# Four message-passing layers: gathers by full tiles of edges, layer three from four buffers, keys among layer four's tables

## The edit

- Layers one and two gather EC = 806 full tiles, cut every 128 edges of the sorted list. The 832 tiles of one window each are now items: each points at a slot of a ring of 64 tiles (`slot_off`), and two items can use one slot. The records of the full tiles are loaded by one DMA a group, beside the records of each item.
- The falls and totals of destinations are summed in PE's free time in the node stage of layer one, and the rows of the first group are staged before the starts of items are known.
- Layer three loads `counts` through four buffers, of 7, 6, 6 and 6 source windows.
- The joined keys, made on VectorE in layer three before, are made between the tables of layer four; the product of relation matrices moves from the start of layer three to that of layer two's edges.
- Update and normalization are done in two parts, of windows 0 to 13 and 14 to 24, and PE turns the first while VectorE makes the second.

```diff
+PARTS = ((0, 7), (7, 13), (13, 19), (19, 25))
+HALVES = ((0, 2 * WPB), (2 * WPB, NW))
+RING = 64
+TAIL = EC % 16
...
-        block_in = [cut(4 * AC).rearrange("p (q c) -> p q c", q=4) for i in range(2)]
+        block_in = [cut(4 * (end - first) * P).rearrange("p (q c) -> p q c", q=4) for first, end in PARTS]
...
+        def load_rows(sp, g):
+
+            sp.dma_start(recs[:, bass.ds(g.n * G, G), :], records[bass.ds(g.n * (G * P), G * P), :].rearrange("(j p) r -> p j r", p=P)).then_inc(s_rows[g.half], 16)
...
             for k in range(G):
-                sp.dma_start(recs[:, bass.ds(g.n * G + k, 1), :].rearrange("p o r -> p (o r)"),
-                             records[bass.ds(starts[k], P), :]).then_inc(s_recs[g.half], 16)
+                sp.dma_start(item_recs[:, g.half * G + k, :], records[bass.ds(starts[k], P), :]).then_inc(s_recs[g.half], 16)
...
-            with pool.Fori(0, TURNS) as it:
-                for h in range(2):
-                    pool.wait_ge(lay.staged, it * 2 + (h + 1))
+            if k == 0:
+                pool.wait_ge(lay.summed, 1)
+            turns = EC // (RING // G * G)
+            with pool.Fori(0, turns) as it:
+                for q in range(RING // G):
+                    pool.wait_ge(lay.staged, it * (RING // G) + (q + 1))
                     pool.sem_inc(pool_held, 1)
-                    for j in range(G):
-                        pool.indirect_dma_start(ring[:, h, j, 0:D], None, table,
-                                                bass.IndirectOffsetOnAxis(stage_row[h][:, j:j + 1], 0)).then_inc(lay.gathered[h], 16)
+                    gather_group(pool, lay, table, q, G)
+            for n in range(turns * (RING // G), -(-EC // G)):
+                pool.wait_ge(lay.staged, n + 1)
+                gather_group(pool, lay, table, n % (RING // G), min(G, EC - n * G))
...
+                    _, slots = nc.values_load_multi_w_load_instructions(
+                        slot_off[0:1, bass.ds(at, G)], engines=[pe.engine], min_val=0, max_val=(RING - 1) * DW,
+                        skip_runtime_bounds_check_because="slots are below RING")
                     pe.wait_ge(s_weighed, it * 2 + (first + h + 1))
...
-                dve.wait_ge(lay.gathered[g.half], (g.turn + 1) * (16 * G))
+                if many == 0:
+                    last.then_inc(s_weighed, 1)
+                    return
+                dve.wait_ge(lay.gathered[g.half], g.turn * (16 * G) + 16 * many)
                 dve.sem_inc(dve_held, 1)
-                nc.vector.tensor_tensor(ring[:, g.half, :, 0:D], ring[:, g.half, :, 0:D], weight[:, ts].unsqueeze(2).broadcast_to([P, G, D]), ALU.mult).then_inc(s_weighed, 1)
+                weight = recs[:, ts, 2].bitcast(F32)
+                nc.vector.tensor_tensor(slots(g), slots(g), weight.unsqueeze(2).broadcast_to([P, G, D]), ALU.mult).then_inc(s_weighed, 1)
...
-            step(Group(TURNS - 1, 0))
-            step(Group(TURNS - 1, 1), left=0)
+            step(Group(TURNS - 1, 0), many=TAIL)
+            step(Group(TURNS - 1, 1), left=0, many=0)
...
+            steps.wait()
+            dve.sem_inc(s_sizes, 1)
+            dve.wait_ge(s_rows[0], 16)
+            stage_rows(Group(0, 0), 0)
...
-            for k in range(3):
-                if k > 0:
-                    norm_dve(dve, steps, k)
...
+            for k in range(2):
+                table_dve(dve, steps, k)
+                if k == 1:
+                    rel3_dve(dve, steps)
+                edge_dve(dve, steps, k)
+                for half_n in range(2):
+                    update_dve(dve, steps, k, half_n)
+                    norm_dve(dve, steps, k + 1, half_n)
+                    if k == 1:
+                        degrees_dve(dve, steps, half_n)
+            sums2_dve(dve, steps)
```

More of the change, by code:

```diff
@@ L38 @@
 T = 832
-assert T >= EC + NW and T % 32 == 0
+assert T >= EC + NW and T % 32 == 0 and EC // 32 * 32 < EC < EC // 32 * 32 + 32 and EC % 32 < 16
 REC = 4
@@ L317, in gnn_kernel @@
         s_recs = [sem(f"s_recs{i}") for i in range(2)]
+        s_rows = [sem(f"s_rows{i}") for i in range(2)]
         s_clear3 = sem("s_clear3")
@@ L391, in store_table @@
                 sp.dma_start(rows[w], piece(w, width)).then_inc(lay.stored[w % 4], 16)
+                if lay is L[0] and w == 16:
+                    sp.wait_ge(s_sorted, 1)
+                    for h in range(2):
+                        load_rows(sp, Group(0, h))
         def piece(w, width):
@@ L619, in node_pe @@
                 return
+            pe.wait_ge(s_sizes, 1)
+            nc.tensor.matmul(sizes_at(0, 1), falls[:, :], ones[:, 0:1], start=False, stop=False, skip_group_check=True).then_inc(s_tiles, 1)
             for w in range(NW):
@@ L629, in node_pe, with sizes_at @@
                 last.then_inc(lay.made, 1)
-                nc.tensor.matmul(acc[:, acc_at(w):acc_at(w) + D], lhsT, loop_sb[:, :], start=False, stop=False, skip_group_check=True)
+                last = nc.tensor.matmul(acc[:, acc_at(w):acc_at(w) + D], lhsT, loop_sb[:, :], start=False, stop=False, skip_group_check=True)
+            last.then_inc(lay.summed, 1)
+        def sizes_at(i, rows):
+            b = ACC_BANKS - 1 if i == 0 else 0
+            return acc[0:rows, b * BANK + WPB * AW + i:b * BANK + WPB * AW + i + 1]
         def clear_acc():
@@ L720, in dense_pe @@
             pe.wait_ge(s_rel, 1)
-            for n in range(2 * QUADS):
-                g, i = n // 2, n % 2
+            for m in range(4 * QUADS):
+                g, i = m // 4, m % 4
                 many = min(4, NW - 4 * g)
@@ L726, in dense_pe @@
                     pe.wait_ge(s_catT, g - 1)
-                n_win = (SW, NW - SW)[i]
-                for j in range(n_win):
+                if m == 2:
+                    pe.wait_ge(L[2].norm, 2)
+                first, end = PARTS[i]
+                for j in range(first, end):
                     for odd in range(min(2, many)):
                         n_cols = (many + 1 - odd) // 2 * P
-                        last = nc.tensor.matmul(acc[odd * D:(odd + 1) * D, g % 2 * BANK:g % 2 * BANK + n_cols], hd[:, i * SW + j, :], block_in[i][:, odd:many:2, j * P:(j + 1) * P],
-                                                start=(i == 0 and j == 0), stop=(i == 1 and j == n_win - 1))
+                        last = nc.tensor.matmul(acc[odd * D:(odd + 1) * D, g % 2 * BANK:g % 2 * BANK + n_cols], hd[:, j, :], block_in[i][:, odd:many:2, (j - first) * P:(j - first + 1) * P],
+                                                start=(j == 0), stop=(j == NW - 1))
                 last.then_inc(s_block_used, 1)
+                if i % 2 == 0:
+                    continue
+                n = m // 2
                 if n == 1:
@@ L745, in dense_pe, with ends_pe @@
                     edges_pe(pe)
-                if i == 0 and g > 0:
+                if i == 1 and g > 0:
                     combine_pe(pe, g - 1)
[L748 to L752, removed]
-            combine_pe(pe, QUADS - 1)
+            combine_pe(pe, QUADS - 1)
+        def ends_pe(pe):
+            pe.wait_ge(s_keys, 1)
+            for c in range(CHUNK):
+                last = nc.tensor.matmul(bank(0)[:, c:c + 1], ends_f[:, c * P:(c + 1) * P], ident[:, 0:1], start=True, stop=True)
+            last.then_inc(s_keyp, 1)
         def flag_blocks(n):
@@ L809, in keys_dve, with spans_dve, joined_dve @@
                 nc.vector.tensor_copy(first_b[:, cols], bank(c)[:, 0:HALF_T])
[L810 to L815, removed]
+                steps.after(nc.vector.tensor_copy(last_b[:, cols], bank(2 + c)[:, 0:HALF_T]))
+        def spans_dve(dve, steps, i, at):
+            after = steps.after
+            spans = key[:, 1:COLS + 1].rearrange("p (t c) -> p t c", c=2)
+            after(nc.vector.scalar_tensor_tensor(node, winrow[:, :], float(P), at[:, :], ALU.mult, ALU.add))
+            after(nc.vector.tensor_scalar(geq[:, :], at[:, :], MAXLOC, None, ALU.is_lt))
+            after(nc.vector.scalar_tensor_tensor(geq[:, :], at[:, :], 0.0, geq[:, :], ALU.is_ge, ALU.mult))
+            after(nc.vector.scalar_tensor_tensor(spans[:, :, i], node, 1.0, geq[:, :], ALU.add, ALU.mult))
+        def joined_dve(dve, steps):
+            after = steps.after
             after(nc.vector.tensor_tensor(geq[:, :], first_b[:, :], last_b[:, :], ALU.is_equal))
@@ L820, in keys_dve, with ends_dve @@
             after(nc.vector.tensor_tensor(joined[:, 0:COLS + 1], key[:, 1:COLS + 2], key[:, 0:COLS + 1], ALU.is_equal))
+        def ends_dve(dve, steps):
+            after = steps.after
             after(nc.vector.tensor_scalar(run_breaks, joined[:, 0:COLS], FLAG, -FLAG, ALU.mult, ALU.add))
[L822 to L826, removed]
+            after(nc.vector.tensor_tensor(ends_f, joined[:, 1:COLS + 1], key[:, 1:COLS + 1], ALU.mult))
+            after(nc.vector.tensor_tensor(ends_f, key[:, 1:COLS + 1], ends_f, ALU.subtract))
             dve.sem_inc(s_keys, 1)
@@ L932, in edge_dve, with stage @@
```

(99 more changed lines are left out.)

219 lines of the change are left out of this document (123 added, 96 removed).

## The program it belongs to

```python
h = jnp.maximum(_layernorm(x), 0.0)
proj = jnp.einsum('ni,rio->rno', h, weight)                  # 8 relations
m = (proj[edge_type_8, src] + h_bias) * edge_weight1
x = x + segment_sum(m, dst) + h @ loop_weight                # layer one

h = jnp.maximum(_layernorm(x), 0.0)
transformed = jnp.einsum('nd,rdo->nro', h, weight)           # 16 relations
x = x + relu(segment_sum(transformed[src, edge_type_16] * edge_weight1, dst))   # layer two

h = jnp.maximum(_layernorm(x), 0.0)                          # layer three
feat_n = h * rsqrt(out_deg)[:, None]
copy_sum = segment_sum(feat_n[src], dst)
inner_sum = segment_sum(feat_n[src] * feat_n[dst], dst)
x = x + (copy_sum @ weight1 + inner_sum @ weight2) * rsqrt(in_deg)[:, None]

h = jnp.maximum(_layernorm(x), 0.0)                          # layer four: typed attention
a = (kw * qw).sum(-1) * rel_pri / sqrt_d                     # 4 heads, 8 edge types
h = segment_sum(m * softmax_over_dst(a), dst)
x = x + typed_linear(h, Wa, ntype)
```

## Where the time went without the edit

| what | us |
|---|---|
| median of 3 runs | 3824.76 |
| profiled execution, its own time | 3821.74 |
| profiled execution, span | 3819.9 |
| PE matmuls busy | 3037.8 (80%) |
| PE weight loads busy | 2785.4 (73%) |
| VectorE (DVE) busy | 2357.0 (62%) |
| GpSimd (POOL) busy | 2532.3 (66%) |
| ScalarE (ACT) busy | 525.2 (14%) |

### One profiled run, no edit

The page is one execution under the profiler, slowest core; times in us unless marked ns, Lnnn a source line. Parts: engine busy times, 40 slices in busy tenths (PEclk is TensorE's granted clock), DMA queues, the critical chain, the costliest instruction groups (busy, mean ns, idle before and its releaser), DMA issues.

```text
span 3819.9 us, 92254 instructions
## 1 busy us (share of the span) xinstructions
PE 3037.8 (80%) x31706; PEld 2785.4 (73%) x31710; DVE 2357.0 (62%) x4455; ACT 525.2 (14%) x1865; POOL 2532.3 (66%) x2528
## 2 busy tenths in 40 slices
PE   5888888888886777888787786786888888888875
PEld 3788887888875677888787776454777777777765
DVE  8777777777775677777777676344444444444444
ACT  2111112211112112211111211110000000000000
POOL 1777777777772777777777775005777777777761
PEclk8888989999888889888889887797555555555555
DMA  4322223111115211111111113843222222222230
GB/s 127 47 45 46 47 46 64 43 42 43 43 43 134 62 41 46 45 41 41 41 41 42 49 41 59 340 168 127 71 78 71 76 72 77 71 77 71 78 52 23
DMA packets 248188, 264.51 MB, mean 69 GB/s; under 512 B 176784, under 2 KB 177680, under 8 KB 247872
## 3 DMA queue, kind: packets, MB, share of 16 engines
q0 software_dynamic: 80688, 112.24, 14.9%
q1 hardware_dynamic: 155414, 109.43, 9.4%
q10 hardware_dynamic: 12026, 42.13, 2.8%
HBM read 185.79 MB, written 77.77 MB: 69 GB/s over the span
## 4 chain that ended last, share of the span: by engine, by line
POOL 57%; issue 23%; PE 8%; SPq 4%; DVE 3%; DMA 3%; ACT 1%; POOLq 0%; DVEq 0%; ACTq 0%
POOL kvT L585 35%; POOL scratch L1402 21%; SPq L429 3%; PE acc L731 1%; PE work L692 1%; PE acc L1142 1%; PE acc L701 1%; DMA scratch<-counts 1%; DMA table<-evac 1%; DMA kvT<-table,stage_row 1%; PE work L1160 1%; SPq L425 0%; PE work L628 0%; PE acc L1351 0%; POOL split_sums L1407 0%
## 5 line engine op out<-in xcount | busy, mean ns | idle before, releaser
L585 POOL DMA_INDIRECT kvT<-table,stage_row x1664 | 1678.1, 1008 | 624.9 <-issue 528.8
L692 PE MATMUL work<-scratch 128*128 128x128 bf16 x20800 | 1338.1, 230 | 253.0 <-ACT work L523 155.5
L692 PEld LDWEIGHTS work<-scratch 128*128 128x128 bf16 x20800 | 1298.6, 104 | 291.3 <-issue 290.9
L969 DVE TENSOR_SCALAR scratch<-iotas,stage_f 128x1664 bf16<-128x1664 f16 x1664 | 1039.4, 685 | 222.3 <-PE work L692 215.4
L1402 POOL DMA_INDIRECT scratch<-table,stage_row x832 | 834.6, 1003 | 510.6 <-issue 266.7
L701 PE MATMUL acc<-kvT,scratch 128*128 128x65 f32 x3328 | 506.0, 323 | 159.8 <-DVE kvT L976 136.9
L701 PEld LDWEIGHTS acc<-kvT,scratch 128*128 128x128 f32 x3328 | 490.3, 238 | 177.2 <-issue 177.2
L1351 PE MATMUL acc<-kvT,scratch 128*128 128x68 f32 x1664 | 368.7, 423 | 69.2 <-issue 69.2
L1351 PEld LDWEIGHTS acc<-kvT,scratch 128*128 128x128 f32 x1664 | 358.8, 332 | 78.8 <-issue 78.8
L1308 PE MATMUL work<-q_parts,scratch 128*128 x2496 | 323.2, 232 | 77.5 <-issue 72.8
L1308 PEld LDWEIGHTS work<-q_parts,scratch 128*128 128x128 bf16 x2496 | 259.5, 104 | 149.7 <-issue 93.3
(11 more groups left out here) (261 smaller groups left out, 1341.3 us busy)
## 6 DMA issues: line engine op xcount, KB each, us to landing
kvT<-table,stage_row POOLq DMA_INDIRECT x1664
scratch<-locals_t SPq DMA_DIRECT2D x52, 512.0 KB, 3.8
counts<-digits ACTq DMA_DIRECT2D x25, 832.0 KB
scratch<-counts SPq DMA_DIRECT2D x25, 832.0 KB, 7.7
counts<-digits ACTq DMA_DIRECT2D x25, 768.0 KB
scratch<-counts SPq DMA_DIRECT2D x25, 768.0 KB, 8.9
recs<-records SPq DMA_DIRECT2D x832, 2.0 KB
table<-evac SPq DMA_DIRECT2D x26, 512.0 KB, 2.8
```

The costliest lines, as they stand in the source:

```text
L585: pool.indirect_dma_start(ring[:, h, j, 0:D], None, table, bass.IndirectOffsetOnAxis(stage_row[h][:, j:j + 1], 0)).then_inc(lay.gathered[h ...
L692: last = nc.tensor.matmul(bank(s // 4)[:, s % 4 * P:(s % 4 + 1) * P], wide[(h * G + j) % WIDE][:, s * P:(s + 1) * P], hotb[h][:, j, :], st ...
L969: last = nc.vector.tensor_scalar(wide[(g.half * G + j) % WIDE], iotas[:, :], stage_f[g.half][:, 0, j:j + 1], None, ALU.is_equal)
```

## Forecast, written ahead of the run

The prediction took GpSimd's queue of indirect gathers to set the pace in both gather layers. Its terms, -14 -10 -11 -4 +3 = -36, and -2 for the halves, gave about -38: 3786 us, range 3765 to 3803.

## On the chip

Run time went up by 4.0%.

The changed kernel takes 3972.88 us (median of 4 runs, 3966.75 to 3991.54) against 3824.23 us before on the same chip: 1.040 of the time before, 95% interval 1.0381 to 1.0419, so 149 us slower.

What follows compares the result with a forecast made beforehand.

Steps and rivals of the forecast that it cites:

- the 2.9 us of slack speaks against it: Layers one and two: VectorE's 2.9 us a group wait for gathered rows, taken as arguing against PE's queue setting the pace.
- The 1.7 us that the prediction read as the reading of registers: PE's weight loads before the summing, layers one and two: 177.2 us waited, 1.7 us a group; again 1.7 for second registers.
- The way to the other side: Summing reads second registers; if PE's queue sets the pace, 104 groups add 177 us, about 3963 us; chance of slower 0.06.
- the chance of 0.06: Whole kernel: the chance given to the change being slower; within 0.2% also had 0.06, faster 0.88.
- Layer one's start: Group 0 gathered while starts and records are worked out; group 1 staged at 93 us, before 103.34: 10 us less.
- the 14 us at the two ends: Ends of both gather layers: fewer gathers shorten only the last two groups, about 7 us each, 14 us in all.
- Layer three: Four smaller buffers let loads run further ahead, and the keys leave this stage: 11 us off.
- -4 us for the relation product: Relation product moved ahead of layer two: removes about 4 us from layer three, puts 1 to 2 us at the new place.
- PE alone needs over 17 of the 20 us a quad: Layer three: PE's own need of over 17 of 20 us a quad, limiting the saving to 11 us.
- From layer four's first gather to the end: Layer four's loop: claimed unchanged.

## Looking back

### Why the prediction was wrong

The main cause. The change makes TensorE read a second set of 16 registers, the slots, just ahead of the sums of each group, and use them as addresses. With that read and its addresses left out, and all else of the change kept, the kernel took 3771.4 us in place of 3972.9 us; with the same read moved to the head of the group, and all the addresses kept, 3815.3 us. The loss of 149 us is the balance of 201 us from the read and its use, and some 52 us gained by the rest. With the sums still taking their rows from fixed places (so that part of the items sum rows of other tiles, at the same amount of work), but a second read put back just ahead of them, the kernel took 3896.9 us: of the 201 us, 125 come with the read where it stands, and 76 with the register in the moving operand's address.

The step that failed: "the 2.9 us of slack speaks against it". The prediction put down 2.9 us a group as VectorE's wait for gathered rows, took the new read to cost 1.7 us a group, and let it fit. Two things in this were wrong.

First, the 2.9 us were VectorE's wait and not room on TensorE (PE), where the read was put. PE's own row had the number: of 159.8 us idle ahead of the sums, 136.9 us were waits for rows that VectorE weights, 1.3 us a group, and only 22.8 us were "issue". The 1.7 us that the prediction read as the reading of registers were mostly this wait, so that the second read came out near that size was luck: with the change "issue" ahead of the sums is 174.2 us, 1.5 us a group more, and the wait is 4.2 us. The read took all of PE's room.

Second, the slack had been reckoned in time at the clock of the kernel before, and the prediction had no term for the clock. With 1 to 2 us idle ahead of nearly every group of sums (95 of 104, and 12 before) the granted clock fell from 0.90 to 0.80 in layer one, a group of 32 sums took 5.6 us in the mean and not 4.9 us, and the counting matmuls behind them were slower too: 179 us more for the same matmuls over both layers, of the 184 us that these layers lost. PE became the pace (46% of the chain that ended last, in place of 8%), so each slow matmul counted. Between the two levels, a group of sums takes 3.78 us at 2.4 GHz and 7.09 us at 1.2 GHz, so one group kept slow costs 3.3 us, twice the read that precedes it.

That the time went with the matmuls and not with PE's idle time shows over all seven kernels. Idle and busy are PE's, of the counting matmuls and the sums of layers one and two:

| kernel | time, us | idle ahead, us | busy, us |
|---|---|---|---|
| before | 3824 | 413 | 1844 |
| changed | 3973 | 410 | 2023 |
| changed, slots neither read nor used | 3771 | 390 | 1843 |
| the same, with a second read ahead of the sums | 3897 | 399 | 1960 |
| the same, with a second read at the head of the group | 3787 | 413 | 1821 |
| changed, slots read at the head of the group | 3815 | 435 | 1836 |
| before, with a second read ahead of the sums | 3927 | 411 | 1960 |

The three slow kernels are those with a second read between the counting matmuls and the sums. At the head of the group the read leaves a gap too, of 1.2 to 1.5 us behind the sums, but the matmuls stay short.

The Trainium skill's page "TensorE: Matmul & The Clock Gate", section "HAM oscillation — how this bites in real kernels", tells of matmul bursts with idle gaps between them that fall back to the slow clock at each gap. The traces agree in kind: in the kernel before, the 32 sums of a group took 4.03 us in the mean with idle under 1 us ahead, 4.89 us with 1 to 2 us, and 7.03 us over 3 us. The gaps of the changed kernel, 1.7 us, are shorter than the DMA waits of the page's case, and gaps of 1.2 to 1.5 us at the head of a group cost little. The same page says of the clock, in its section "What's actually happening", that "the default state is throttled, and activity releases the throttle"; that is a reason to ask of a new wait what it does to the clock, which the prediction did not.

The way to the other side that the prediction named, 3963 us, came within 10 us of the measured time by luck. It added 1.7 us x 104 = 177 us of waiting. PE's idle ahead of its two groups of matmuls was 413 us before and 410 us after: the new wait replaced waits for the weighted rows, and the 179 us came as slower matmuls. With the read alone put into the kernel before, 105 us were lost, not 177. That the chance of 0.06 was too small could be seen in the trace of before: PE was busy 591 us of the 700 from 400 to 1100 us, and where its waits ahead of the sums were long, slow sums already followed.

Point by point for the rest. The first is read from the kernel with the slots left out (span 3769.0 us against 3819.9), since there the gathers set the pace as the prediction assumed; the others from the changed kernel:

- Layer one's start (-10 us): group 1 was gathered from 95.2 us and not 103.3 us, 8 us earlier. With the 14 us at the two ends this should have made 24 us by the end of layer two. It made 13: 2365.3 us against 2378.3 us, with 1 to 2 us for the relation product in it. The gathers of layer two did end 32 us earlier, but the last two groups of counting still had to be done behind them.
- Layer three (-11 us, and -4 us for the relation product): too small. From the end of layer two's sums to layer four's first gather the changed kernel takes 196.4 us and not 228.8 us, 32 us less, more than twice the 15 us. The part ahead of the first matmul with the counts fell from 21.5 to 15.8 us, 5.7 us for the 4 us foreseen for the relation product. The part from there to layer four's first transposes fell from 134.0 to 108.0 us, 26 us where the prediction had 11 us: this is the mis-sized term. The keys left this part too, so what the four buffers gave alone isn't measured. The prediction held that PE alone needs over 17 of the 20 us a quad. PE was busy 15.9 us of 20.2 in the quad from 2438 us, and part of it at a low clock, behind a wait of 4.5 us for a load: 52 matmuls in 8.6 us, where the changed kernel does 51 in 5.9 us with no wait ahead. A quad of the changed kernel took 16.5 us with PE busy 13.6 us.
- From layer four's first gather to the end (no change foreseen): 7 us less, 1206.1 us against 1212.8 us. No run took this apart.

Layer three in the chain of waits after (start, duration, what):

```profile
2602.74 13.33 DMA scratch<-counts
2616.12 2.83 PE acc L789 x24
2620.29 12.28 DMA scratch<-counts
2632.62 2.83 PE acc L789 x24
2636.78 12.68 DMA scratch<-counts
```

Before, a quad took about 20 us: the chain there alternated 8.6 us of matmuls on a buffer with a reload of the same buffer, 10.4 us. After, the loads of consecutive quads start 17.6 and 16.5 us apart, and only the last quarter's matmuls, 2.83 us, stand between them in the chain. The stage is now held by the loads, and its clock rose too. Both kernels' stretches from the end of layer two's sums to layer four's gathers, before and then after:

```profile
2379.00:2607.00 228.00, 178.25 (x1131) 108.07 (x1131) 94.61 (x180) 30.96 (x53) 0.00 (x0) 0.85 0.65 251
```

```profile
2563.00:2759.00 196.00, 158.59 (x1083) 95.19 (x1083) 96.10 (x186) 32.57 (x60) 0.21 (x1) 0.94 0.77 293
```

The bytes moved a second rose from 251 to 293 GB/s, and the clock from 0.85 to 0.94 with less idle time between the matmuls. PE's busy time fell by 20 us for nearly as many matmuls (1,083 records and 1,131), which fits the same coupling as in the loops, the other way round.

What stays open: why a moving operand with a register in its address costs 76 us with the read ahead of the sums, and 28 us with the read at the head. Of the 76 us the traces show 10 us as idle time and 63 us as longer matmuls, at a clock of 0.80 in place of 0.82; they don't show how the address itself takes time. It is open too why a gap between the counting matmuls and the sums costs so much more clock than one nearly as long behind the sums. That the clock follows the gaps was not tried with gaps alone, without a read in them; it rests on the traces and on the two pairs of runs in which only the place of the second read changed.

### What to carry to other kernels

Take an engine's slack from its own rows, and from the wait right where the new work goes: here PE had 1.3 us a group there, while VectorE's 2.9 us said nothing of PE. An engine has less room than its idle time says when its clock depends on its gaps: ask of a new wait not only how long it is, but where it stands and what runs behind it. Try a register read in more than one place of the loop: the same read cost 125 us in one place and 16 us in the other, with PE idle about as long in both. When a slack estimate decides the sign of a forecast, weigh the other side by how near the engine is to its limit at its slower clock.

### What the runs showed of the hardware

- A second read of 16 registers between the counting matmuls and the sums left TensorE idle longer ahead of the sums, in single groups 1.76 us in place of 0.48 us, in the mean 1.5 us a group more "issue" time (22.8 us in all before, 174.2 us after). At the head of the group it wasn't hidden either: 84 of 97 groups had 1.5 us idle behind the sums in the mean, where the changed kernel had no gap over 0.5 us.
- The same 32 passes of the sums took 3.78 us or 7.09 us, by the clock; with gaps of 1 to 2 us ahead of them the mean lay between 4.9 and 5.5 us in all seven kernels. PE was idle for 16 to 17% of layer one's loop in both kernels (184 of 1111 us before, 199 of 1219 us after) and the mean clock of the loop still went from 0.89 to 0.81, so the share of idle time alone doesn't tell it.
- The changed kernel moves the records twice, 361,053 packets against 248,188, and with the slots left out it was still 51 us faster than before: what over 110,000 small packets more may cost is less than the rest of the change gains.
